# Turning the softmax maxima on VectorE in 32x32 blocks instead of on TensorE

## What was changed

`negmax` is laid out heads by token halves, so that each of its four blocks of 32 partitions is a 32x32 square. VectorE turns the four squares into `negmax_t`, now 32 partitions by 128 tokens, right after the maxima and the expert choice of its step and ahead of `low_q` and `add_x1`. The TensorE transposes, the ScalarE copy and the semaphore between them are gone; the DMA reads 32 rows of 128 elements instead of 16 of 256, and some waits are retargeted.

```diff
-        negmax = sb("negmax", [P, 2, QT, HEADS])
-        negmax_t = sb("negmax_t", [HEADS, 2, TOK], F32R)
+        negmax = sb("negmax", [P, 2, HEADS, QT])
+        negmax_t = sb("negmax_t", [2 * HEADS, 2, P])
...
-                sp.dma_start(q_stack[3::32, buf].bitcast(F32), negmax_t[:, n % 2, :].bitcast(F32)
-                             ).then_inc(max_in[buf], 16)
+                sp.dma_start(q_stack[3::32, buf].rearrange("p s (q t) -> p (s q) t", q=QT).bitcast(F32),
+                             negmax_t[:, n % 2, :]).then_inc(max_in[buf], 16)
...
-            def max_transposed(n):
-                par = n % 2
-                act.wait_ge(tmax_done, n + 1)
-                if n >= 2:
-                    act.wait_ge(max_in[(n - 2) % QB], 16 * ((n - 2) // QB + 1))
-                nc.scalar.copy(negmax_t[:, par, :], maxt_bank(n)[0:HEADS, 0, :]).then_inc(maxt_done, 1)
...
-                if 1 <= n <= RAMP:
-                    pe.wait_ge(maxt_done, n)
...
-            def transpose_max(n):
-                par = n % 2
-                pe.wait_ge(max_done, 4 * (n + 1))
-                if n >= RAMP:
-                    pe.wait_ge(exp_done, GROUPS * (n - 1) + 2)
-                for q in range(QT):
-                    mm = nc.tensor.transpose(maxt_bank(n)[0:HEADS, 0, q * P:(q + 1) * P], negmax[:, par, q, :], ident)
-                mm.then_inc(tmax_done, 1)
...
-                if live(n + 3) and n + 3 >= RAMP:
-                    pe.wait_ge(maxt_done, n + 4)
-                elif live(n + 2):
+                if live(n + 2):
                     pe.wait_ge(exp_done, GROUPS * (n + 2) + 2)
...
                 if t in FILLERS:
+                    pe.wait_ge(max_done, 4 * t + 3)
                     keep_busy(bank_c, FILLERS[t])
...
-                        dve.wait_ge(tmax_done, n - 1)
+                        dve.wait_ge(maxt_done, n - 1)
                 for tile in tiles:
-                    nc.vector.tensor_reduce(negmax[:, par, :, SLOTS * tile:SLOTS * (tile + 1)],
+                    nc.vector.tensor_reduce(negmax[:, par, SLOTS * tile:SLOTS * (tile + 1)].rearrange("p s q -> p q s"),
...
+            def transpose_max(n):
+                par = n % 2
+                dve.wait_ge(max_done, 4 * (n + 1))
+                if n >= 2:
+                    dve.wait_ge(max_in[(n - 2) % QB], 16 * ((n - 2) // QB + 1))
+                for b in range(P // 32):
+                    rows = slice(32 * b, 32 * (b + 1))
+                    tr = nc.vector.transpose(negmax_t[:, par, rows], negmax[rows, par].rearrange("p h q -> p (h q)"))
+                tr.then_inc(maxt_done, 1)
...
                 if live(t - 4) and not late(t - 4):
                     route_best(t - 4)
+                if live(t):
+                    transpose_max(t)
```

More of the change, by code:

```diff
@@ L202, in xattn_moe_kernel @@
         smax_done = sem("smax_done")
-        tmax_done = sem("tmax_done")
         s_done = sem("s_done")
@@ L228, in xattn_moe_kernel @@
         STEPS = range(-3, B + 6)
-        def maxt_bank(n):
-            return bank_d if n < RAMP else bank_f
         def live(n):
@@ L582, in _ @@
                     exp_group(t - 1, 1)
-                if live(t) and t < RAMP:
-                    max_transposed(t)
                 if live(t - 1):
@@ L598, in _ @@
                     relu(t - 5, 0)
-                    if live(t):
-                        max_transposed(t)
                     relu(t - 5, 1)
@@ L853, in _ @@
                     keep_busy(bank_e, 2)
-                if live(t) and t < RAMP:
-                    transpose_max(t)
                 if t == 0:
```

## What the kernel has to compute

```python
x = x + _L0_xattn_ref(_layernorm(x), ctx_1024, ctx_1024, Wq, bq, Wk, bk, Wv, bv, Wo, bo)
x = x + _L0_ffn_ref(_layernorm(x), Wr, br, W1, b1, W2, b2)
# attention: scores = Q K^T / sqrt(8); weights = softmax(scores); attn = weights V; attn Wo^T + bo
# ffn: top1 = argmax(mean over tokens of x @ Wr + br); relu(x @ W1[top1] + b1[top1]) @ W2[top1] + b2[top1]
```

## Where the time went without the edit

| | before |
|---|---|
| time, median of 3 runs | 168.96 us (168.59 to 170.85) |
| span of the profiled execution | 168.9 us |
| TensorE busy | 148.9 us (88%) |
| VectorE busy | 120.9 us (72%) |
| ScalarE busy | 110.7 us (66%) |
| GpSimd busy | 108.4 us (64%) |
| step from 90.28 to 98.00: TensorE, VectorE busy | 7.68 and 7.03 of 7.72 us |
| chain that ended last | TensorE 67%, ScalarE 9%, GpSimd 7%, VectorE 6%, issue 6%, DMA 2% |

### Its profile

How to read it: one execution, slowest core, us unless ns; L and a number is a source line. 1 busy time by engine, 2 the same in 40 slices (tenths; PEclk the granted TensorE clock), 3 DMA queues, 4 the chain that set the end, 5 groups by cost and what they waited for, 6 DMA issues and landing times.

```text
span 168.9 us, 4124 instructions
## 1 busy us (share of the span) xinstructions
PE 148.9 (88%) x1226; PEld 112.8 (67%) x1226; DVE 120.9 (72%) x334; ACT 110.7 (66%) x278; POOL 108.4 (64%) x186
## 2 busy tenths in 40 slices
PE   7879189797649999999999999999998999779793
PEld 5546055454527878788787878787876777558583
DVE  4579753889596898989898987979797926453211
ACT  3224766868667879889896969787593846243440
POOL 7265777077565799898987777473835585595210
PEclk9999857999995999999999999999999999999999
DMA  5837426374324645564727465564636444355141
GB/s 162 202 124 245 162 66 252 131 236 146 123 53 163 177 152 194 172 194 139 239 97 257 134 211 191 177 205 159 208 128 204 138 167 124 144 169 171 45 162 33
DMA packets 24582, 27.27 MB, mean 161 GB/s; under 512 B 4464, under 2 KB 19952, under 8 KB 24560
## 3 DMA queue, kind: packets, MB, share of 16 engines
q1 hardware_dynamic: 22704, 26.13, 47.0%
q10 hardware_dynamic: 1856, 0.88, 2.0%
HBM read 12.58 MB, written 2.10 MB: 87 GB/s over the span
## 4 chain that ended last, share of the span: by engine, by line
PE 67%; ACT 9%; POOL 7%; DVE 6%; issue 6%; DMA 2%; SPq 0%; ACTq 0%; POOLq 0%; DVEq 0%
PE bank_g L804 15%; PE bank_g L692 10%; PE bank_c L776 6%; PE bank_g L742 6%; PE bank_d L776 5%; PE bank_q L755 5%; PE bank_e L729 4%; POOL xn L402 4%; PE bank_a L729 3%; PE bank_a L673 3%; PE bank_f L820 3%; DMA ctx_sb<-in_ctx_t 2%; ACT probs_t L522 2%; POOL rstd L396 2%; ACT hid_t L562 2%
## 5 line engine op out<-in xcount | busy, mean ns | idle before, releaser
L804 PE MATMUL bank_g<-ew,hid_t 128*128 128x128 f32 x256 | 32.5, 280 | 1.4 <-ACT hid_t L562 1.2
L804 PEld LDWEIGHTS bank_g<-ew,hid_t 128*128 128x128 f32 x256 | 30.3, 191 | 4.1 <-issue 4.0
L995 DVE RECIPROCAL inv_sum<-denom 128x256 f32<-128x256 f32 x16 | 27.7, 1732 | 0.1
L402 POOL TENSOR_SCALAR xn<-x,mv,rstd 128x128 f32<-128x128 f32 x32 | 25.3, 799 | 1.7
L916 DVE TENSOR_TENSOR y_sb<-bank_g,x_b 128x256 f32<-128x256 f32 x16 | 6.8, 425 | 18.7 <-PE bank_g L804 17.9
L439 POOL TENSOR_TENSOR x_b<-x,ew 128x256 f32<-128x256 f32 x16 | 11.7, 730 | 11.1 <-DMA ew<-in_experts 10.5
L562 ACT ACTIVATE hid_t<-bank_c,ew 128x256 f32<-128x256 f32 x32 | 13.5, 475 | 8.1 <-PE bank_c L776 8.1
L530 ACT COPY heads_sb<-bank_g 128x512 f32<-128x512 f32 x16 | 9.4, 586 | 14.0 <-PE bank_g L692 14.0
L393 POOL TENSOR_TENSOR ve<-mv,eps_sb 128x2 f32<-128x2 f32 x16 | 3.1, 197 | 24.0 <-DVE mv L965 24.0
L692 PE MATMUL bank_g<-probs_t,v_all 128*32 128x256 f32 x256 | 17.7, 395 | 0.7 <-ACT v_all L500 0.3
L776 PE MATMUL bank_c<-xn_t,ew 128*128 128x256 f32 x64 | 16.6, 382 | 0.0
(11 more groups left out here) (96 smaller groups left out, 398.4 us busy)
## 6 DMA issues: line engine op xcount, KB each, us to landing
q_stack<-q_parts SPq DMA_DIRECT2D x48, 128.0 KB, 2.3
ew<-in_experts SPq DMA_DIRECT2D x16, 320.0 KB, 3.0
ew<-in_experts SPq DMA_DIRECT2D x16, 258.0 KB, 2.7
denom<-heads_sb SPq DMA_DIRECT2D x16, 128.0 KB, 2.1
numer<-heads_sb SPq DMA_DIRECT2D x16, 128.0 KB, 2.1
out_y<-y_sb SPq DMA_DIRECT2D x16, 128.0 KB, 2.0
x_sb<-in_x SPq DMA_DIRECT2D x2, 768.0 KB, 4.9
k_stack<-k_parts SPq DMA_DIRECT2D x6, 128.0 KB, 2.1
```

The costliest lines, as they stand in the source:

```text
L402: nc.gpsimd.tensor_scalar(xn2[:, par, q, :], x1[:, n % 3, q, :], mv2[:, par, q, 0:1], rstd2[:, par, q, :], ALU.subtract, ALU.mult).then_in ...
L804: mm = nc.tensor.matmul(bank_g[:, 0, q * P:(q + 1) * P], hid_t[:, c, q * P:(q + 1) * P], w2_of(par, c), start=(c == 0 and q == 0), stop=(c ...
L995: nc.vector.reciprocal(inv_sum[:], denom[:, n % 2]).then_inc(inv_done, 1)
```

## Forecast, written ahead of the run

The prediction took a ring from VectorE's maxima through add_x1 and GpSimd to the next scores as binding, or nearly so, beside a nearly full TensorE. 168.96 + 4.1 (steady steps) - 1.3 (ramp) = 171.8 us, range 168.9 to 173.6.

## On the chip

Slower: a run takes 4.6% more time than it did.

| | before | after |
|---|---|---|
| time, median | 169.89 us (168.59 to 170.85, 4 runs) | 177.89 us (177.46 to 177.93, 4 runs) |
| span of the profiled execution | 168.9 us | 176.0 us |
| TensorE busy | 148.9 us | 145.4 us |
| VectorE busy | 120.9 us | 132.0 us |
| start of item 0's maxima, VectorE | 11.48 us | 10.37 us |

The ratio of the times is 1.046, with a 95% interval of 1.039 to 1.054: slower by about 8 us. (The kernel before was run once more beside the changed one, so its median is 169.89 here.)

The account below looks back on a forecast made before the run.

Parts of the forecast that it names:

- the ring binds: Steady steps: the loop from VectorE's maxima through add_x1, statistics, norm2, transpose2 and next scores already limits, or nearly so.
- The sign: Steady step shown: transpose2's weight load starts at 97.56 us, just behind xn, ready at 97.51.
- The way to a faster kernel that the prediction kept open: TensorE alone sets the step; nine steps give back 2.0 us, the ramp 1.3: 165.7 us; faster by over 2%: 0.07.
- TensorE's two turns are worth nothing in the steady steps: Steady steps: removing 0.22 us a step of TensorE work, off the ring, was counted as no gain.
- The price of a turn: VectorE ahead of add_x1: 0.11 to 0.14 us per turn, 0.45 for four, 4.1 us more over nine steady steps.
- the prediction's own sum: Whole kernel: 168.96 us before, plus 4.1 in steady steps, minus 1.3 in the ramp, gives 171.8 us.
- the analogy: VectorE: no row prices a turn, so two tiny aggregations taking 0.25 us, 0.13 each, served as the measure.
- The ramp: First steps: removed TensorE and ScalarE work lies on the chain, added turns fall into VectorE's waits; 1.3 us gained.
- this second term: The 1.3 us counted back in the first steps, including 0.52 us of TensorE in step 1 and 0.32 of ScalarE in step 2.
- The tail: End of the kernel: said to have none of this work, so nothing was counted for it.

## Looking back

### Why the direction of the prediction was right and its size wrong

**The cause of the slowdown.** Four turns on VectorE stand ahead of the residual add `add_x1`, on a ring that already set the steady step: maxima, `add_x1`, statistics, GpSimd's normalisation, the transpose of its result, the next step's scores, the next maxima. They lengthen it by their whole 0.86 us. The steady steps went from 7.74 to 8.62 us, nine of them cost 8.0 us, and the kernel went from 169.89 to 177.89 us. Putting such turns, with results that nobody reads, into the kernel before gave 178.42 us; moving the real ones behind the statistics gave 170.63.

**That the ring binds** was read from the trace ahead of the result, and held. The sign was a weight load on TensorE that started 0.05 us behind the end of GpSimd's `xn`, although TensorE was busy for 7.68 us of a step of 7.72. One turn over all 128 partitions, added to the ring of the kernel before, delayed `add_x1` by 0.12 us and lengthened the step by 0.09, from which I estimate that the ring had at most about 0.03 us of room. The way to a faster kernel that the prediction kept open, in which TensorE sets the step and the ring has half a microsecond to spare, had the limit wrong.

**That TensorE's two turns are worth nothing in the steady steps** held as well. They were 0.22 us of each step on the chain that ended last, which was 67% TensorE. With the VectorE turns behind the statistics, and TensorE's gone, the last two steps took 7.74 us, as before. TensorE, with two transposes less to do, was busy for 7.72 us in one of them and for 7.50 in the other: a TensorE that is busy for nearly the whole step does not show that it sets the step.

**The price of a turn was the step that failed.** The prediction took 0.11 to 0.14 us for each, by analogy with two small aggregations that take 0.25 us together, 4.1 us in nine steps. In the changed kernel the four delay the add by 0.86 us, 0.21 each, and the nine steps lose 8.0 us. With 8.0 in place of 4.1 the prediction's own sum is 168.96 + 8.0 - 1.3 = 175.7 us, already above its range, which ended at 173.6. The measured 177.89 is 2.2 us more. Three smaller differences add up to about that: the kernel before has a median of 169.89 us over four executions and not 168.96, the stretch from item 0 to item 6 gave back 0.34 us and not 1.3, and the tail took 0.54 more.

**Why the analogy failed.** Its price was right for a turn that overlaps with its neighbours: alone ahead of the add, one 32x32 block took 0.12 us to the start of the add, and four turns over all 128 partitions took 0.10 each. The four blocks of the change read partitions 0, 32, 64 and 96 onwards in turn and all write partitions 0 to 31. Each of them starts only 0.20 to 0.21 us after the one ahead, which is its whole length of 0.20, and the add starts 0.23 after the last one. So in the traces these instructions run one behind the other without overlap.

```profile
95.69 0.82 DVE L906 STREAM_TRANSPOSE negmax_t<-negmax 32x32 f32<-32x32 f32 x4
96.55 0.42 DVE L931 TENSOR_TENSOR x<-bank_g,x_bo 128x256 f32<-128x256 f32 x1
```

The Trainium skill, "VectorE: DVE Perf Modes", section "Two Vector instructions with no wait between them", has a model for this: an instruction is held until every earlier Vector instruction has finished if its input starts in another group of 32 partitions than the last input from the same memory. By that rule the second, third and fourth turn and the add behind them are held, and the lone block and the turns over 128 partitions are not. The traces of these four kernels (the changed one, one turn over 128 partitions, four of them, one block) agree: 0.21 us for the turns in the one case, 0.10 to 0.12 in the others. The runs don't separate the input's group from other differences between the second, third and fourth block and the first, so the rule itself is supported here and not isolated: that the four blocks cost 0.86 us is shown, why they do is argued.

**VectorE's total work is not the cause.** After the change VectorE is busy for 7.64 us of a step of 8.61 while it still has the next item's statistics, and for 7.17 of 8.60 when it has them no more: the same step with 0.47 us less work. Four turns aside in the kernel before, the same work at two places, took 178.42 us ahead of `add_x1` and 170.82 behind the statistics. What the turns still cost behind the statistics (with the real ones, most steps take 7.88 us where VectorE is busy for 7.63, and 7.74 where it is for 7.16) was not traced to a wait.

**The ramp** was put at 1.3 us gained, and up to item 6 the changed kernel is 1.45 us ahead; that the two agree is luck. Of the 1.45 us, 1.11 are there at the first maxima of item 0, before any turn has run (10.37 against 11.48 us; 10.63 to 11.13 in the five kernels that kept TensorE's turns and got turns aside on VectorE from step 5 on). From there to item 6 the kernel before takes 48.24 us and the changed one 47.90, a gain of 0.34, and the five others took 47.64 to 48.28. So this second term was too large as well: the removed work stood on the chain, but no gain of 1.3 us is seen. What took its place in the ramp stays open.

**The tail**, counted as free of this work, took 0.54 us more. It holds the four turns of item 15.

### What to carry to other kernels

Before work moves to an engine that has idle time, look for rings across steps: an instruction that starts right behind another engine's end, step after step, is a sign of one, even where another engine is busy for nearly the whole step, as TensorE was here (7.68 of 7.72 us). The place in the engine's order then decides: 0.86 us of turns cost 0.88 us a step ahead of the ring's next link, and 0.0 to 0.14 in most steps behind it. Price a new instruction by its start-to-start distance in the company that it will have; a sequence across partition groups went at twice the price of the same number of turns over all partitions.

### What was not expected of the hardware

One VectorE instruction turned all four 32x32 blocks of a 128x32 tile in 0.18 us, as long as one block alone took (0.18). The Trainium skill, "VectorE: DVE Perf Modes", section "The three transpose paths", says that a tile is turned as "independently-transposed 32×32 blocks"; the equal lengths here fit with the four blocks being turned side by side.

Four turns in a row, each from another group of 32 partitions, did not overlap: 0.21 us from start to start, against 0.10 for four in a row over 128 partitions.
